# The order of two groups of transposes in a step of an inverse spherical-harmonic block

### Which function is being tuned?

```python
x0 = group_norm(x, 32 groups)
y = layer_norm_over_channels(x0) * ln1_g + ln1_b
xf = sht(y)                                   # DFT over longitude, Legendre over latitude
yf = einsum('bihw,oihw->bohw', xf[:32 x 32 modes], w_spec_r + 1j * w_spec_i)
y = gelu(isht(yf) + conv1x1(x0, skip_w, skip_b))
z = layer_norm_over_channels(y) * ln2_g + ln2_b
z = conv1x1(gelu(conv1x1(z, fc1_w, fc1_b)), fc2_w, fc2_b)
out = x + gelu(y + z)
```

### What does the change do?

`turn` goes ahead of `spread_rstd` in each step, and signals once after its first four transposes (`s_gta`) and once after its last four (`s_gtb`), where one signal (`s_gt`) followed all eight. `mlp_norm` waits for the first signal ahead of the first four statistics and for the second ahead of the last four. In the steps at the start that had no wait ahead of `turn`, a wait for the statistics of the step before is added.

```diff
@@ -221,7 +221,8 @@
         s_zx = [sem(f"s_zx{k}") for k in range(TURNS)]
         s_y = sem("s_y")
         s_g1 = sem("s_g1")
-        s_gt = sem("s_gt")
+        s_gta = sem("s_gta")
+        s_gtb = sem("s_gtb")
         s_2st = sem("s_2st")
         s_2sum = sem("s_2sum")
         s_2sq = sem("s_2sq")
@@ -790,10 +791,14 @@
                     pe.wait_ge(s_r, n - 2)
                 elif not (first and i < 2):
                     pe.wait_ge(s_r, n - 1)
+                elif n:
+                    pe.wait_ge(s_2st, n)
                 for t in range(TILES):
                     ins = nc.tensor.transpose(banks(0 if end else 2, 2)[:, t * 128:(t + 1) * 128], g[i % 4][:, t * 128:(t + 1) * 128],
                                               c_ident[:, :])
-                ins.then_inc(s_gt, 1)
+                    if t == TILES // 2 - 1:
+                        ins.then_inc(s_gta, 1)
+                ins.then_inc(s_gtb, 1)
 
             def hidden(n, i, first):
                 if not (first and i == 0):
@@ -836,10 +841,10 @@
                         inverse_slice(b + 1, i - first, False)
                     if not (first and i < 2):
                         hidden(n - 2, i - 2, first)
+                    if not (first and i < 1):
+                        turn(n - 1, i - 1, first, last)
                     if not (first and i < 2):
                         spread_rstd(n - 2, i - 2)
-                    if not (first and i < 1):
-                        turn(n - 1, i - 1, first, last)
 
             for i in range(SLICES - 1):
                 inverse_slice(0, i, True)
@@ -1209,9 +1214,10 @@
                 nc.vector.tensor_tensor(hs[i % 2], banks(5, 1), hc[i % 2], ALU.mult).then_inc(s_hs, 1)
 
             def mlp_norm(n, i):
-                dve.wait_ge(s_gt, n + 1)
                 at = 0 if n == B * STEPS - 1 else 2
                 for t in range(TILES):
+                    if t % (TILES // 2) == 0:
+                        dve.wait_ge(s_gtb if t else s_gta, n + 1)
                     ins = nc.vector.bn_stats(l2_st[i % 2][:, t, :], banks(at, 2)[:, t * 128:(t + 1) * 128])
                 ins.then_inc(s_2st, 1)
                 dve.wait_ge(s_2st, n + 1)
```

### What does the profiler show before the change?

How to read it: one execution, slowest core, us unless ns; L and a number is a source line. 1 busy time by engine, 2 the same in 40 slices (tenths; PEclk the granted TensorE clock), 3 DMA queues, 4 the chain that set the end, 5 groups by cost and what they waited for, 6 DMA issues and landing times.

```text
span 892.7 us, 19984 instructions
## 1 busy us (share of the span) xinstructions
PE 772.7 (87%) x7798; PEld 532.6 (60%) x7798; DVE 555.6 (62%) x1751; ACT 389.4 (44%) x586; POOL 428.9 (48%) x422
## 2 busy tenths in 40 slices
PE   0778999999988986576799999999999999999994
PEld 0657778878875865355355655556556565554552
DVE  5987898888502321113056777777677776776665
ACT  0454455554620100000046565565556556556563
POOL 0686778777810000000016555565665556556565
PEclk9897899998978988778899999999999999999997
DMA  9798989999889999999785677678767677585442
GB/s 350 265 330 294 311 278 291 285 314 304 262 324 400 368 418 419 395 419 406 237 245 190 229 248 255 221 229 278 236 218 278 212 267 254 198 280 202 176 143 117
DMA packets 126447, 248.76 MB, mean 279 GB/s; under 512 B 8338, under 2 KB 83218, under 8 KB 114322
## 3 DMA queue, kind: packets, MB, share of 16 engines
q1 hardware_dynamic: 122438, 242.38, 77.1%
q10 hardware_dynamic: 3916, 5.12, 1.6%
HBM read 176.03 MB, written 71.43 MB: 277 GB/s over the span
## 4 chain that ended last, share of the span: by engine, by line
POOL 29%; PE 21%; issue 19%; DMA 15%; DVE 12%; ACT 2%; ACTq 1%; SPq 0%; POOLq 0%; DVEq 0%
POOL arena L536 15%; POOL l_r L528 11%; DMA arena<-in_w_spec 11%; DVE ln_st L1101 5%; DVE gn_st L1054 5%; PE ps L601 4%; PE ps L567 4%; PE ps L585 4%; PE ps L681 3%; PE ps L649 1%; DMA arena<-in_x 1%; POOL arena L475 1%; DMA spec_y<-extra 1%; PE ps L769 1%; DMA spec_x<-arena 1%
## 5 line engine op out<-in xcount | busy, mean ns | idle before, releaser
L528 POOL TENSOR_TENSOR l_r<-l_w,minus_half 128x8 f32<-128x8 f32 x64 | 105.4, 1647 | 379.5 <-DVE l_w L1093 379.5
L536 POOL TENSOR_TENSOR arena<-arena 128x1024 f32<-128x1024 f32 x63 | 149.5, 2373 | 5.4 <-ACT arena L998 5.4
L976 ACT ACTIVATE arena<-ps,gn_cur 128x1024 f32<-128x1024 f32 x64 | 71.3, 1115 | 146.5 <-PE ps L778 146.5
L1201 DVE TENSOR_TENSOR arena<-ps,arena 128x1024 f32<-128x1024 f32 x64 | 78.3, 1224 | 80.4 <-PE ps L825 80.4
L769 PE MATMUL ps<-arena,skip_s 128*128 128x512 f32 x256 | 122.4, 601 | 5.0 <-issue 3.8
L1101 DVE BATCH_NORM_STATS2 ln_st<-ps 128x6 f32<-128x128 f32 x512 | 107.4, 275 | 24.6 <-PE ps L567 24.4
L681 PE MATMUL ps<-arena,extra 128*16 128x128 f32 x2048 | 81.2, 317 | 42.1 <-DMA arena<-in_w_spec 36.3
L1215 DVE BATCH_NORM_STATS2 l_st<-ps 128x6 f32<-128x128 f32 x512 | 107.4, 281 | 7.1 <-PE ps L794 5.3
L877 ACT ACTIVATE extra<-ps 128x512 f32<-128x512 f32 x128 | 76.2, 596 | 68.2 <-DVE ln_st L1101 67.5
L567 PE MATMUL ps<-c_ident,arena 128*128 128x128 f32 x512 | 82.0, 312 | 24.7 <-POOL arena L475 24.4
L681 PEld LDWEIGHTS ps<-arena,extra 128*16 128x16 f32 x2048 | 68.0, 112 | 54.9 <-DMA arena<-in_w_spec 39.1
(11 more groups left out here) (77 smaller groups left out, 1084.0 us busy)
## 6 DMA issues: line engine op xcount, KB each, us to landing
arena<-in_x SPq DMA_DIRECT2D x63, 1024.0 KB, 6.2
arena<-in_w_spec SPq DMA_DIRECT2D x11, 4224.0 KB
out_dram<-arena SPq DMA_DIRECT2D x63, 512.0 KB, 3.4
spec_x<-arena SPq DMA_DIRECT2D x64, 256.0 KB, 2.6
arena<-spec_x SPq DMA_DIRECT2D x32, 512.0 KB, 7.2
spec_x<-arena SPq DMA_DIRECT2D x126, 128.0 KB, 3.3
arena<-in_w_spec SPq DMA_DIRECT2D x15, 1024.0 KB, 21.7
arena<-spec_x SPq DMA_DIRECT2D x8, 1024.0 KB
```

Source lines behind the costliest of these rows:

```text
L528: nc.gpsimd.tensor_tensor(l2_r[i % 2][:, :], l2_w[i % 2][:, 3, :], minus_half[:, :], ALU.pow)\
L536: nc.gpsimd.tensor_tensor(ob[i % 2], r2[i % 2], xb[:, k * STEP:(k + 1) * STEP], ALU.add)\
L1201: nc.vector.tensor_tensor(rr[i % 2], banks(6 if last and n < B * STEPS - 1 else 2, 2), g[i % 4], ALU.add).then_inc(s_r, 1)
```

### How fast was the old version?

| what | value |
|---|---|
| time, median of 3 runs (lowest to highest) | 893.38 us (888.88 to 893.68) |
| the profiled execution: its time, its span | 894.49 us, 892.7 us |
| mean granted clock of TensorE over the span | 0.928 |
| busy share: TensorE matmul, VectorE, ScalarE, GpSimd | 87%, 62%, 44%, 48% |
| TensorE matmul busy, 560 to 640 us (inside the inverse part) | 78.62 of 80.00 us, granted clock 1.00 |
| VectorE busy, 560 to 640 us | 58.45 of 80.00 us |

### Faster or slower?

Run time went up by 0.67%.

The kernel takes 898.13 us with the change (median of 10 runs, 896.19 to 901.55) and 892.79 us without it (median of 10 runs): the ratio is 1.0067, with a 95% interval of 1.0046 to 1.0087. It is slower, by 5.3 us in the medians and by 4.1 to 7.8 us by the interval.

A forecast was written before the change was run, and what follows sets the result against it. TensorE was taken to bound the inverse part. The sum was 893.4 + 3.2 (bank wait) + 1.4 (steps with a slice) - 0.7 (last sample with tail), about 897.3 us; 897.2 us was expected, range 892.5 to 900.5 us.

The forecast's parts named there:

- The transposes of the activations have a wait of their own: In 20 steps without a slice, TensorE resumes about 0.16 us later, waiting for VectorE's sum to free two PSUM banks: 3.2 us.
- The step that prepares the skip weights should absorb the delay: This step already has TensorE waiting for the skip weights, so the later transposes of the activations should add no time.
- The steps with a slice lose 0 to 0.1 us each, 1.4 us in sum: In 28 steps holding part of the next sample's inverse Legendre product, statistics move about 0.87 us, nearly using 0.93 us slack.
- The halves of the signal bring nothing in the steady steps: In steady steps, the split signal gains nothing because the statistics follow the hidden layer's scaling, after both sets of transposes.
- The last sample gains: In the last sample, the projection has other banks, so about seven TensorE waits of 0.17 us go: 1.2 us gained.
- the tail: At the end of the last sample, later statistics were to cost some 0.5 us.

### Why the time was forecast well and the sum behind it was not

The forecast was 897.2 us with a range of 892.5 to 900.5 us; 898.13 us came out. A change of at most 0.5% either way was held the likeliest (0.52, against 0.38 for slower by more); the kernel came out 0.67% slower (0.46 to 0.87%). The main cause of the slowdown is the new order of the two groups of transposes, through two waits that cost about the same. In the 20 steps without a slice TensorE now waits for VectorE to free the projection's banks (6.38 to 6.59 us, 4.2 us in sum); with the projection moved to other banks in these steps they took 6.14 us and the kernel 890.24 us. In seven steps, those that prepare the next sample's skip weights, VectorE's copy of two numbers per partition stands still longer beside GpSimd's addition (the step went from 7.09 to 7.68 us, 4.1 us in sum); with the copy and the scaling moved to ScalarE the step took 6.59 us and the kernel 888.98 us. The last sample gives back 1.8 us.

- **The transposes of the activations have a wait of their own: right, the size a little low.** The prediction read from the end of the sum that TensorE would resume 0.16 us later, and took 0.06 us for the signal (its figures give 0.15 us). The measured step is 0.21 us longer: the sum ends at 704.28 us and the first transpose starts at 704.42 us, 0.14 us later. 20 x 0.21 us is 4.2 us in place of 3.2 us.
- **The step that prepares the skip weights should absorb the delay: wrong, and this is the step that failed.** It costs 0.59 us in each of 7 steps. The prediction took TensorE's wait for the skip weights as slack with a fixed end, and did not ask what sets that end. It was GpSimd: VectorE's copy, 158 ns when nothing is beside it, lasted 1.64 us before and 2.23 us after, and ended 0.02 to 0.03 us after GpSimd's addition in both. The change moved the end of the statistics back by some 0.6 us against the next projection (from 0.93 to 0.32 us ahead of it), with them the reciprocal deviations that GpSimd makes first, and with them the addition, which started 0.39 us behind VectorE's sum before and 0.99 us after. The Trainium skill, in "SBUF — State Buffer", section "Who interferes with whom", says that a VectorE copy in a 2-port mode contends with GpSimd and that the one that comes second is blocked until the other has finished. The trace agrees in that the copy starts after the addition (by 0.75 us before and 0.16 us after) and ends just behind it; that the port is what holds it is the page's reading, as the runs took the copy away from VectorE and did not vary the port.
- **The steps with a slice lose 0 to 0.1 us each, 1.4 us in sum: not so.** They kept their 7.03 us. The term took 0.87 us for the delay of the statistics; it was 0.62 us (from 4.42 to 5.04 us behind the projection), since the four transposes of the deviations start 0.93 us later against the projection (3.79 in place of 2.86 us behind it), but the scaling starts 0.64 us after them where it was 0.80 us before, and the statistics follow the scaling 0.15 us closer. So 0.3 us of room is left ahead of the next projection.
- **The halves of the signal bring nothing in the steady steps: right.** With the order alone changed and one signal kept after all eight transposes, the kernel took 900.04 us and the steps had the same lengths as with both.
- **The last sample gains: right, and more than forecast.** Its seven step intervals went from 44.85 to 43.05 us, 1.8 us in place of 1.2 us, and the tail lost 0.7 us in place of 0.5 us. There the projection has other banks, and the steps run at 6.14 us, as the 20 steps did when their projection was moved to other banks. Each of them gained 0.24 us where the listed wait was 0.17 us: the transposes start 1.01 us behind the start of the product with fc1 (859.30 to 860.31 us), where they started 1.24 us behind it (855.70 to 856.94 us). The listed wait counts from the modelled end of that product.

The forecast of the time came out near partly by luck, as the terms missed on both sides: on one, 4.1 us overlooked for the skip weights and 1.0 us too little for the bank wait; on the other, 1.4 us too much for the steps with a slice and about 0.7 us too little gain in the last sample and in one step of the first (6.51 to 6.17 us). By the steps the change costs 6.9 us where 3.9 us were summed; the runs show 5.3 us, with 4.1 to 7.8 us by the interval.

### What carries over to other kernels?

Moving an instruction that waits behind another one pays only when the other is ready; read from the timeline when the operands and the banks of the one that moves up come free. An idle stretch of the engine absorbs a delay only if what ends it does not move as well: follow the instruction that ends it back to its own releaser, also where it waits for an engine and not for data. Here a copy of two numbers per partition on VectorE cost what was left of the GpSimd addition beside it, 1.64 or 2.23 us, and TensorE waited for it; on ScalarE, which was idle there for 0.8 us, it took 0.20 us.

### What did the runs show of the hardware that was not expected?

In the kernel with the change a VectorE copy of 128 x 2 numbers took 158 ns ahead of the first step and 2232 ns in the median beside GpSimd's addition, while VectorE's sums of one operand from PSUM and one from SBUF kept their 1.22 to 1.23 us beside that addition. A second VectorE instruction behaved like the copy: in the tail the first of the variance instructions, on 128 x 8 numbers with both operands in SBUF, took 0.92 us where its median is 0.17 us, and it ended 0.03 us after two of GpSimd's additions (877.39 and 877.36 us). And TensorE started 0.14 us after the end of VectorE's sum (704.28 to 704.42 us) and 0.10 us after the end of VectorE's scaling of the skip weights (713.34 to 713.44 us), where it had started 0.06 us after the end of ScalarE's copy of the deviations before (702.47 to 702.53 us).
